# Four graph layers: lane numbers and triangle in PSUM, one bias product a group, GpSimd gathers written out

### What is the reference?

```python
h = relu(layernorm(x))                                     # ahead of every layer
# layer 1: h @ W, softmax attention per edge, weighted sum by dst, Wo, batch norm
# layer 2: sums go to the node that is the SOURCE of the edge (rows are unsorted)
ew = where(src == dst, 0, edge_weight)
x += segment_sum(ew, src)[:, None] * (h @ lin1.T + b1) \
   + segment_sum(ew[:, None] * (h @ weight)[dst], src) + h @ lin2.T + b2
# layer 3: a radial MLP per edge gives four weights of 32 channels
w = (silu(silu(emb @ w0 + b0) @ w1 + b1) @ w2 + b2).reshape(-1, 4, 32)
msg = products of w, the gathered row [src] and the edge's direction
x += segment_sum(msg, dst) @ W_out / 16
# layer 4: degree-normalised sum, layer norm, relu
x += relu(layernorm(segment_sum((h @ W)[src] * norm[:, None], dst) + bias))
```

### Which lines change?

Stages two and four copy the lane numbers 0 to 127 of every partition into PSUM once, and stage two the lower triangle too; the comparisons that make hotB, hotA and (stage four) hot, and the product that makes `before`, read them there. In stage three the bias of the radial MLP is added by one product over 512 columns ahead of the four w2 products, where it was one product of 128 columns behind each. Stages three and four load all source numbers once (`src_cols`, 128 x 1632), and GpSimd's 403 groups stand in its program one by one.

```diff
 # stage two
+                    psK = ps("psK1", [P, 4, P])
+                    numbers, below = psK[:, 0, :], psK[:, 1, :]
...
                             nc.vector.memset(psD[:, 0:TN], 0.0)
+                            nc.vector.tensor_copy(numbers, lane)
+                            link(nc.vector.tensor_copy(below, K[:, CT:CP]))
...
-                                nc.vector.tensor_tensor(hotB[:, s, :, :], lane.unsqueeze(1).to_broadcast([P, U, P]),
+                                nc.vector.tensor_tensor(hotB[:, s, :, :], numbers.unsqueeze(1).to_broadcast([P, U, P]),
...
-                                nc.vector.tensor_tensor(hotA[:, s, :, :], lane[:, 0:TN].unsqueeze(1).to_broadcast([P, U, TN]),
+                                nc.vector.tensor_tensor(hotA[:, s, :, :], numbers[:, 0:TN].unsqueeze(1).to_broadcast([P, U, TN]),
...
-                                link(nc.vector.tensor_tensor(before[:, :, :], same[:, s, :, :], K[:, CT:CP].unsqueeze(1).to_broadcast([P, U, P]), ALU.mult))
+                                link(nc.vector.tensor_tensor(before[:, :, :], same[:, s, :, :], below.unsqueeze(1).to_broadcast([P, U, P]), ALU.mult))
 # stage three
-                    index = sb("index2", [P, R, U], I32)
+                    index = sb("index2", [P, T], I32)
...
+                            sp.dma_start(index[:, :], a["src_cols"]).then_inc(s_index, 16)
...
                                 sp.wait_ge(s_mid, n + 1)
-                                sp.dma_start(index[:, r, :], a["src_groups"][bass.ds(n, 1), :, :].rearrange("b p t -> (b p) t")).then_inc(s_index[r], 16)
...
-                            def gather(n, g, r):
-                                pool.wait_ge(s_index[r], 16 * g + 16)
+                            pool.wait_ge(s_index, 16)
+                            for n in range(EDGE_GROUPS):
+                                pool.wait_ge(s_mid, n + 1)
                                 pool.nop(nofuse=True)
                                 for u in range(U):
+                                    at = n * U + u
                                     nc.gpsimd.indirect_dma_start(
-                                        out=rows[:, r, u, :], out_offset=None, in_=table2[:, :],
-                                        in_offset=bass.IndirectOffsetOnAxis(ap=index[:, r, u:u + 1], axis=0)).then_inc(s_rows[r], 16)
+                                        out=rows[:, n % R, u, :], out_offset=None, in_=table2[:, :],
+                                        in_offset=bass.IndirectOffsetOnAxis(ap=index[:, at:at + 1], axis=0)).then_inc(s_rows[n % R], 16)
...
+                                nc.tensor.matmul(psW[:, r % 2, :, :], three[:, :], b2row[:, :].unsqueeze(1).to_broadcast([P, U, P]), start=True, stop=False)
...
                                 for u in range(U):
-                                    nc.tensor.matmul(psW[:, r % 2, u, :], h2[:, r % 2, (u % 2) * P:(u % 2 + 1) * P], w2[:, u // 2, :], start=True, stop=False)
-                                    done = nc.tensor.matmul(psW[:, r % 2, u, :], three[:, :], b2row[:, :], start=False, stop=True)
+                                    done = nc.tensor.matmul(psW[:, r % 2, u, :], h2[:, r % 2, (u % 2) * P:(u % 2 + 1) * P], w2[:, u // 2, :], start=False, stop=u == U - 1)
 # stage four: index and GpSimd as in stage three, the gather released by s_done, and
+                numbers = ps("psK3", [P, 512])[:, 0:P]
...
+                        nc.vector.tensor_copy(numbers, lane)
...
-                                one_hots(hot[:, (r + 1) % 2, :, :], n + 1).then_inc(s_hot, 1)
+                                one_hots(hot[:, (r + 1) % 2, :, :], n + 1, numbers).then_inc(s_hot, 1)
```

More of the change, by code:

```diff
@@ L178, in nodes, with one_hots @@
             return table[0:TN * P, :].rearrange("(t p) c -> p t c", p=P)[:, :, 0:width]
-        def one_hots(dst, n):
+        def one_hots(dst, n, numbers=lane):
             return nc.vector.tensor_tensor(
-                dst, lane.unsqueeze(1).to_broadcast([P, dst.shape[1], P]),
+                dst, numbers.unsqueeze(1).to_broadcast([P, dst.shape[1], P]),
                 REL[:, bass.ds(n * dst.shape[1], dst.shape[1])].unsqueeze(2).to_broadcast([P, dst.shape[1], P]),
@@ L1388, in build @@
                     s_rows = gathered2
-                    s_index, s_base = (sem(n, R) for n in ("s_index_e2", "s_base_e2"))
+                    s_index, s_base = sem("s_index_e2"), sem("s_base_e2", R)
                     with nc.Block() as block:
@@ L1399, in _ @@
                             for r in range(R):
-                                sp.wait_ge(s_index[r], 16 * uses(EDGE_GROUPS, R, r))
                                 sp.wait_ge(s_base[r], 16 * uses(EDGE_GROUPS, R, r))
@@ L1404, in _ @@
                         def _(pool):
-                            def gather(n, g, r):
-                                pool.wait_ge(s_index[r], 16 * g + 16)
+                            pool.wait_ge(s_index, 16)
+                            for n in range(EDGE_GROUPS):
+                                pool.wait_ge(s_mid, n + 1)
                                 pool.nop(nofuse=True)
                                 for u in range(U):
+                                    at = n * U + u
                                     nc.gpsimd.indirect_dma_start(
-                                        out=rows[:, r, u, :], out_offset=None, in_=table2[:, :],
-                                        in_offset=bass.IndirectOffsetOnAxis(ap=index[:, r, u:u + 1], axis=0)).then_inc(s_rows[r], 16)
-                            ring(pool, EDGE_GROUPS, R, gather)
+                                        out=rows[:, n % R, u, :], out_offset=None, in_=table2[:, :],
+                                        in_offset=bass.IndirectOffsetOnAxis(ap=index[:, at:at + 1], axis=0)).then_inc(s_rows[n % R], 16)
                             for r in range(R):
@@ L1580, in build @@
                 last = EDGE_GROUPS - 1
-                index = sb("index3", [P, R, U], I32)
+                index = sb("index3", [P, T], I32)
                 rows = sb("rows3", [P, R, U, C])
@@ L1584, in build @@
                 psS = ps("psS3", [P, 4, 512])
+                numbers = ps("psK3", [P, 512])[:, 0:P]
                 s_chain, s_hot, s_sum, s_free, s_done = (sem(n + "_e3") for n in ("s_chain", "s_hot", "s_sum", "s_free", "s_done"))
                 s_rows = gathered3
-                s_index = sem("s_index_e3", R)
+                s_index = sem("s_index_e3")
                 s_rowsB, s_own, s_gate = (sem(n + "_e3") for n in ("s_rowsB", "s_own", "s_gate"))
@@ L1592, in _ @@
                     def _(sp):
-                        def load(n, g, r):
-                            sp.wait_ge(s_done, n + 1)
-                            sp.dma_start(index[:, r, :], a["src_groups"][bass.ds(n, 1), :, :].rearrange("b p t -> (b p) t")).then_inc(s_index[r], 16)
+                        sp.dma_start(index[:, :], a["src_cols"]).then_inc(s_index, 16)
                         for i, name in enumerate(("bias", "ln_gamma", "ln_beta")):
                             sp.dma_start(rowsB[:, i, :], a["L3_gnn_" + name].unsqueeze(0).to_broadcast([P, C])).then_inc(s_rowsB, 16)
-                        ring(sp, EDGE_GROUPS, R, load)
-                        for r in range(R):
-                            sp.wait_ge(s_index[r], 16 * uses(EDGE_GROUPS, R, r))
+                        sp.wait_ge(s_index, 16)
                     @block.gpsimd
                     def _(pool):
-                        def gather(n, g, r):
-                            pool.wait_ge(s_index[r], 16 * g + 16)
+                        pool.wait_ge(s_index, 16)
+                        for n in range(EDGE_GROUPS):
+                            pool.wait_ge(s_done, n + 1)
                             pool.nop(nofuse=True)
                             for u in range(U):
+                                at = n * U + u
                                 nc.gpsimd.indirect_dma_start(
-                                    out=rows[:, r, u, :], out_offset=None, in_=table3[:, :],
-                                    in_offset=bass.IndirectOffsetOnAxis(ap=index[:, r, u:u + 1], axis=0)).then_inc(s_rows[r], 16)
-                        ring(pool, EDGE_GROUPS, R, gather)
+                                    out=rows[:, n % R, u, :], out_offset=None, in_=table3[:, :],
+                                    in_offset=bass.IndirectOffsetOnAxis(ap=index[:, at:at + 1], axis=0)).then_inc(s_rows[n % R], 16)
                         for r in range(R):
@@ L1633, in _ @@
                         dve.sem_inc(s_free, 4)
-                        one_hots(hot[:, 0, :, :], 0).then_inc(s_hot, 1)
+                        one_hots(hot[:, 0, :, :], 0, numbers).then_inc(s_hot, 1)
                         def add(n, g, r):
                             if not (isinstance(n, int) and n == last):
-                                one_hots(hot[:, (r + 1) % 2, :, :], n + 1).then_inc(s_hot, 1)
```

(1 more changed line is left out.)

### What does the profiler show before the change?

The page is one execution under the profiler, slowest core; times in us unless marked ns, Lnnn a source line. Parts: engine busy times, 40 slices in busy tenths (PEclk is TensorE's granted clock), DMA queues, the critical chain, the costliest instruction groups (busy, mean ns, idle before and its releaser), DMA issues. The chain is left out here.

```text
span 10255.7 us, 157616 instructions
## 1 busy us (share of the span) xinstructions
PE 5540.4 (54%) x30687; PEld 4758.7 (46%) x30687; DVE 6456.5 (63%) x17551; ACT 1852.7 (18%) x3224; POOL 7505.2 (73%) x6460
## 2 busy tenths in 40 slices
PE   1444444444555555555555458888888644444443
PEld 1333333333444444444444457777777533333332
DVE  3666666665666666666556579999999633333334
ACT  0222222221222222111111122222222200000001
POOL 1777777773588888888888847777777577777775
PEclk8555555555655555555555579999999755555555
DMA  3444444447566766666666632222222222222222
GB/s 92 114 111 106 109 112 111 112 104 133 88 105 107 108 104 104 103 102 102 102 98 101 94 86 56 56 56 56 56 56 56 51 51 52 52 52 52 52 52 51
DMA packets 1206136, 861.98 MB, mean 84 GB/s; under 512 B 524728, under 2 KB 1041215, under 8 KB 1205478
## 3 DMA queue, kind: packets, MB, share of 16 engines
q0 software_dynamic: 386880, 430.42, 25.1%
q1 hardware_dynamic: 817996, 427.61, 17.6%
q10 hardware_dynamic: 1036, 1.96, 0.1%
HBM read 709.38 MB, written 149.81 MB: 84 GB/s over the span
## 5 line engine op out<-in xcount | busy, mean ns | idle before, releaser
L1270 POOL DMA_INDIRECT sums<-sumrows,index x1612 | 2736.5, 1698 | 710.4 <-issue 326.0
L663 POOL DMA_INDIRECT rows<-table,index x1612 | 1648.2, 1022 | 786.0 <-issue 485.1
L1609 POOL DMA_INDIRECT rows<-table,index x1612 | 1572.1, 975 | 571.8 <-issue 458.0
L1409 POOL DMA_INDIRECT rows<-table,index x1612 | 1536.8, 953 | 512.6 <-issue 461.1
L1671 PE MATMUL psS<-hot,rows 128*128 128x128 f32 x3224 | 834.4, 440 | 1249.5 <-DMA rows<-table,index 1228.7
L1238 PE MATMUL psX<-same,hotW 128*128 128x128 f32 x3224 | 818.6, 434 | 1197.6 <-DVE hotW L1141 1195.8
L1671 PEld LDWEIGHTS psS<-hot,rows 128*128 128x128 f32 x3224 | 717.8, 328 | 1366.2 <-issue 1363.3
L1238 PEld LDWEIGHTS psX<-same,hotW 128*128 128x128 f32 x3224 | 713.5, 325 | 1314.7 <-DVE hotW L1141 1312.5
L1643 DVE TENSOR_TENSOR ACC<-ACC,psS 128x128 f32 x1612 | 465.1, 289 | 1182.7 <-PE psS L1671 1007.2
L1247 PE MATMUL psV<-win,mix 128*128 128x129 f32 x3224 | 782.3, 418 | 346.5 <-ACT mix L1204 341.5
L1502 PE MATMUL psS<-hot,mid 128*128 128x128 f32 x6448 | 893.5, 282 | 3.9 <-DVE mid L1468 3.5
(11 more groups left out here) (302 smaller groups left out, 9680.2 us busy)
## 6 DMA issues: line engine op xcount, KB each, us to landing
win<-table SPq DMA_DIRECT2D x1612, 64.5 KB
srow<-src_f SPq DMA_DIRECT2D x403, 256.0 KB, 4.3
rows<-table,index POOLq DMA_INDIRECT x4836, 2.5
HN<-rel_f SPq DMA_DIRECT2D x102, 512.0 KB, 4.8
relB<-rel_f SPq DMA_DIRECT2D x102, 512.0 KB, 6.6
er<-limbs SPq DMA_DIRECT2D x1632, 3.0 KB
sums<-sumrows,index POOLq DMA_INDIRECT x1612
ACC<-edge_marks SPq DMA_DIRECT2D x204, 96.0 KB
```

What stands on the lines that cost most here:

```text
L663: nc.gpsimd.indirect_dma_start(out=rows[:, r, k, :], out_offset=None, in_=table0[:, :], in_offset=bass.IndirectOffsetOnAxis(ap=index[:, r, ...
L1270: nc.gpsimd.indirect_dma_start(out=sums1[u][:, :], in_=sums[:, s, u, :], in_offset=None, compute_op=ALU.add, out_offset=bass.IndirectOffse ...
L1409: nc.gpsimd.indirect_dma_start(out=rows[:, r, u, :], out_offset=None, in_=table2[:, :], in_offset=bass.IndirectOffsetOnAxis(ap=index[:, r, ...
L1609: nc.gpsimd.indirect_dma_start(out=rows[:, r, u, :], out_offset=None, in_=table3[:, :], in_offset=bass.IndirectOffsetOnAxis(ap=index[:, r, ...
```

### How fast was the old version?

| What | Value |
| --- | --- |
| median of 3 runs (lowest to highest) | 10255.76 us (10237.25 to 10262.34) |
| the profiled execution: its time, its span | 10257.57 us, 10255.7 us |
| busy over the span | POOL 7505.2 (73%), DVE 6456.5 (63%), PE 5540.4 (54%), PEld 4758.7 (46%), ACT 1852.7 (18%) |
| stage two, 5300 to 5500 us | POOL 169.80 busy in 100 instructions, DVE 119.64, PE 101.63; granted PE clock 0.53 |
| stage three, 7600 to 7700 us | POOL 75.93 busy in 80 instructions, DVE 91.07, PE 86.97; granted PE clock 1.00 |
| stage four, 8000 to 10000 us | POOL 1462.65 busy in 1500 instructions, DVE 776.65, PE 840.63; granted PE clock 0.52 |

### Did it help?

New time over old: 0.9761, so faster.

| What | Value |
| --- | --- |
| median of 8 runs, changed (lowest to highest) | 10007.32 us (10001.65 to 10019.18) |
| median of 8 runs, before, same chip | 10260.27 us (10222.76 to 10268.61) |
| ratio | 0.9761, 95% interval 0.9748 to 0.9773 |
| span of the profiled execution | 10018.2 us, where it was 10255.7 us |

The account below looks back on a forecast made before the run. The prediction took GpSimd making indirect DMAs back to back to bound all three edge stages. Stage two -215, stage four -52 and the source-number load +10 gave -257 us, so 9999 us, range 9945 to 10090.

Parts of the forecast that it names:

- GpSimd bounds the stages: All three edge stages: GpSimd makes indirect DMAs back to back, 0.30 us of issue between two, no other wait.
- The mechanism: Stages two and four: a making started under a two-SBUF VectorE operation is delayed by about what is left of it.
- Which operation held the delays: Stage two: delay shown under the product `before`, 1.89 us against 1.54; the changed comparisons were counted with it, not sized.
- stage two was put at 215 us: Stage two: mean making 1698 ns down to 1540 over 1612 DMAs is 255 us, of which 215 was taken.
- stage four was put at 52 us: Stage four: mean making 975 ns down to 940 is 56 us, of which 52 was taken.
- stage three was put at nothing: Stage three: 1.25 us per DMA is already the bare length and gap, its comparison unchanged, so no gain.
- The one load of all source numbers: Stages three and four: it delays the first gather by an estimated 5 us each, 10 us lost.
- What was said to bring nothing: Bias products, dropped index loads and written-out GpSimd code: no gain, as TensorE and SyncE don't set the pace.
- the fear of 0.1 us more for each of 3224 gathers: Two stages' straight GpSimd code, fetched as it runs, could cost 322 us, giving about 10320 us; chance of slower 0.04.

### Why was the prediction right?

**The main cause.** GpSimd makes the accumulating DMAs and gathers of stages two and four back to back and so sets their pace. A making that began while VectorE ran an operation with both operands in SBUF waited until that operation was over. Moving one operand (the lane numbers, the triangle) to PSUM took that wait away: stage two's mean making fell from 1698 to 1571 ns and stage four's from 975 to 948 ns over 1612 DMAs each, 204.7 and 43.5 us, and the span fell by 237.5 us. With the PSUM reads as the only change the kernel took 10002.6 us, as the whole change did (10007.3); with the whole change but the same copies in SBUF it took 10267.0 us, against 10272.2 of the kernel before on that chip.

**GpSimd bounds the stages.** Right. The gap between two makings was 0.30 us before and after. In the kernel before only 2 of stage two's 1612 gaps were longer than 0.35 us (219 us together), and one each in stages three and four. The idle time ahead of the makings stayed within 5 us in each stage (710.4 and 712.5 us in stage two), so what the makings lost, the span lost. The first-to-last stretch of stage two's DMAs shrank by 203.4 us.

**The mechanism.** Right, up to a constant: the prediction put the delay at about what was left of the two-SBUF operation when the making started, and it is 0.12 us less than that. In the kernel before a making that began 0.21 us into the triangle product `before`, with 0.47 us of it left, took 1.89 us, 0.35 over the bare 1.54. In the changed kernel one that began 0.16 us into this product, which now reads PSUM, took the bare 1.54 us. The Trainium skill states this as a rule: on the page "SBUF — State Buffer", section "Who interferes with whom", a VectorE instruction with two SBUF inputs contends with a GpSimd instruction that reads SBUF, because its second input comes through the read interface that the two engines share, and one with at most one SBUF input outside the two-port modes does not. The traces agree: a making at the head of three such operations was held up by 1.73 us, while in the changed kernel 335 makings that began under the three operations with a PSUM operand took under 1 us more than the shortest, all together, and 121 that began under the reduction 0.2 us.

**Which operation held the delays.** This was the one weak step. The prediction showed the delay on the triangle product and took the comparisons that make the 0/1 matrices hotB and hotA with it without sizing them. Put back into SBUF alone, the triangle cost 63 us and the two comparisons cost 100 us. With both back the makings grew by 243 us, 82 us more than with each alone (61.5 and 99.7). By their starts, 77 of these 82 us fall on makings that began under hotW, the 0/1 matrix that is made right ahead of the three: hotB, hotA and the product stand without a gap, so that such a making waits for all of them (3.27 us in place of 1.54).

**The terms of the sum.** The forecast was 257 us off, to 9999; the medians gave 253, to 10007, and the two profiled executions 237.5. Against the latter, stage two was put at 215 us and gave 203.4, stage four was put at 52 us and gave 43.5, stage three was put at nothing and grew by 6.2. The one load of all source numbers was put at 10 us for two stages, an estimate that no row supported; the stretches ahead of stages three and four grew by 4.4 us and shrank by 1.2 us, about 3 us together. So the gain was put some 20 us too high in two terms and the loss in two others about 1 us too high, and that the total came within 8 us of the median is in part luck. What stays of stage two's delays, 47.7 us, lies under `same` (23.4 us), the comparison of edge sources that still reads two SBUF operands, under hotW (11.2 us), and in makings that began just ahead of the product of radius and cutoff (8.0 us). In stage four 13.3 us stay over the bare 0.940 us, 7.7 of them in 14 gathers under two operations of the closing part.

**What was said to bring nothing.** Right. The single bias product, the one load and the written-out GpSimd code together gave a ratio of 0.9996 (0.9982 to 1.001) with the copies in SBUF. Stage three's makings went from 953 to 957 ns, but they were 959 ns also where only stages two and four had been touched, so that is no effect of the new code. The written-out code cost nothing either: the gap before a gather stayed 0.30 us, one gap a stage was longer than 0.35 us as before, and the fear of 0.1 us more for each of 3224 gathers came to nothing.

### What carries over to other kernels?

Where GpSimd's indirect DMAs set the pace, look at the spread of one making, not only at its mean: if the median is the bare length and the mean lies well above, see in the timeline which VectorE operation the long ones started under. A constant operand of a frequent two-operand VectorE operation can be copied to PSUM once. Price a run of such operations by how long it lasts without a gap, not operation by operation: here both groups back in SBUF cost more than the two single costs together. Look also at starts shortly ahead of an operation, not only at those inside it.

### What did the runs show that had not been expected?

- What runs about 0.1 us after a making's start decides. With only the triangle back in SBUF, 164 makings began 0.07 to 0.10 us ahead of the triangle product: 76 were held up by 0.63 to 0.66 us, though they had started first, and 88 took the bare 1.54 us, with the product no more than 0.01 us longer under them. What separates the two is not shown. In the section "SBUF: two separate sides" the Trainium skill's page "SBUF — State Buffer" calls the shared ports a lock held for the whole instruction, whoever comes first. For VectorE's operation the trace agrees; for GpSimd's making it does not, since 76 makings that had started first were held up, and the product ran at full speed inside the others.
- Delays of neighbours don't add: 61.5 and 99.7 us of making alone, 243.2 us together (204.7 us by the kernel before).
- The comparison reads PSUM as fast as SBUF: 0.69 us for 128 x 512 in stage four in both kernels.
- Stage one, which the change leaves alone, has the same wait. In the changed kernel 158 of its gathers began under comparisons of 128 x 1024 with both operands in SBUF, 1.23 us each, and took 122.8 us longer than the bare 0.940 us. Its row is below. What a PSUM copy would bring there was not tried.

```profile
L663 POOL DMA_INDIRECT rows<-table,index x1612 | 1651.5, 1025 | 782.0 <-issue 484.3
```
